# State-space part: the first group's convolutions and taps between the links of the first dt chain, and statistics of two groups ahead of the last residual

**Profile.** The page is one execution under the profiler, slowest core; times in us unless marked ns, Lnnn a source line. Parts: engine busy times, 40 slices in busy tenths (PEclk is TensorE's granted clock), DMA queues, the critical chain, the costliest instruction groups (busy, mean ns, idle before and its releaser), DMA issues. The chain is left out here.

```text
span 888.6 us, 16307 instructions
## 1 busy us (share of the span) xinstructions
PE 783.3 (88%) x5274; PEld 557.7 (63%) x5274; DVE 627.1 (71%) x1740; ACT 537.4 (60%) x1036; POOL 562.5 (63%) x899
## 2 busy tenths in 40 slices
PE   1379999999999895999748999999999999959997
PEld 1268888888888773666534456555555555546665
DVE  1356778777778643888665868988787776537885
ACT  2224443344344324989645878888888787728885
POOL 0266566666766611887632488769778866757785
PEclk9859999999999899999956999999999999979999
DMA  7411211111121100000000000000000000000112
GB/s 215 110 27 31 51 28 28 41 42 27 28 54 28 28 14 1 1 1 0 2 0 7 0 2 7 3 1 1 8 1 1 8 1 1 1 0 25 47 48 72
DMA packets 57740, 22.07 MB, mean 25 GB/s; under 512 B 20960, under 2 KB 57312, under 8 KB 57664
## 3 DMA queue, kind: packets, MB, share of 16 engines
q1 hardware_dynamic: 57664, 21.13, 9.2%
HBM read 11.49 MB, written 9.63 MB: 24 GB/s over the span
## 5 line engine op out<-in xcount | busy, mean ns | idle before, releaser
L1352 DVE SCALAR_TENSOR_TENSOR arena<-bank,convw_sb,arena 128x510 f32<-128x510 f32 (+2 forms) x192 | 142.6, 745 | 37.3 <-ACT arena L876 32.5
L644 POOL TENSOR_TENSOR arena<-arena 128x768 f32<-128x768 f32 x64 | 115.0, 1817 | 12.9 <-ACT arena L903 12.9
L621 POOL TENSOR_TENSOR arena<-ff,arena 128x512 f16<-128x512 f32 x64 | 73.7, 1161 | 23.1 <-ACT arena L844 21.0
L556 POOL TENSOR_TENSOR leaf_tmp<-leafV 32x14 f32<-32x14 f32 (+6 forms) x224 | 56.2, 251 | 33.0 <-DMA leafV<-LT_dram 17.8
L741 ACT ACTIVATE xn<-x_all,shift,rstd 128x128 f32<-128x128 f32 x136 | 55.6, 480 | 33.3 <-DVE shift L988 33.2
L1734 PE MATMUL bank<-xnT,win_sb 128*128 128x512 f32 x128 | 72.5, 651 | 3.2 <-DVE arena L1352 3.2
L839 ACT ACTIVATE ff<-bank 128x512 f32<-128x512 f32 x96 | 56.3, 586 | 30.9 <-PE bank L1645 30.7
L540 POOL TENSOR_TENSOR var_eps<-mv,eps_cols 128x4 f32<-128x4 f32 x34 | 7.6, 223 | 105.0 <-DVE mv L981 86.5
L748 ACT ACTIVATE ff<-bank 128x256 f32<-128x256 f32 (+2 forms) x80 | 34.0, 425 | 66.0 <-PE bank L1489 37.5
L560 POOL TENSOR_TENSOR leafV<-leafV,leaf_tmp 32x14 f32<-32x14 f32 (+6 forms) x224 | 62.6, 279 | 17.5
L897 ACT ACTIVATE arena<-bank 128x384 f32<-128x384 f32 x128 | 60.1, 491 | 21.9 <-PE bank L1750 21.7
(11 more groups left out here) (202 smaller groups left out, 2260.6 us busy)
## 6 DMA issues: line engine op xcount, KB each, us to landing
LT_dram<-arena SPq DMA_DIRECT2D x16, 256.0 KB, 2.4
ff<-R_dram SPq DMA_DIRECT2D x16, 256.0 KB, 2.9
out<-x_all SPq DMA_DIRECT2D x8, 512.0 KB, 3.2
x_all<-in_L_attn_a_x SPq DMA_DIRECT2D x7, 512.0 KB, 7.0
tab<-in_tables SPq DMA_DIRECT2D x1, 513.0 KB, 5.2
x_all<-in_L_attn_a_x SPq DMA_DIRECT2D x2, 256.0 KB, 3.1
R_dram<-tab SPq DMA_DIRECT2D x2, 256.0 KB, 2.7
leafV<-LT_dram SPq DMA_DIRECT2D x16, 32.0 KB, 2.6
```

What stands on the lines that cost most here:

```text
L556: nc.gpsimd.tensor_tensor(prod, V[:, s:s + 1, s + 1:LEAF].broadcast_to([leaf_rows, s, below]), V[:, 0:s, s:s + 1].broadcast_to([leaf_rows, ...
L621: nc.gpsimd.tensor_tensor(of_block(hl[u], j), hidT[u][:, j, :], of_block(hh[u], j), ALU.subtract).then_inc(hl_done[u], 1)
L644: nc.gpsimd.tensor_tensor(score[h], cb[g % 2], hgam[h], ALU.mult).then_inc(score_done, 1)
L1352: nc.vector.scalar_tensor_tensor(acc_of[:, :, s:SEQ], src_of[:, :, 0:SEQ - s], convw_sb[:, r, TAPS - 1 - s:TAPS - s], acc_of[:, :, s:SEQ], ...
```

**Starting point.**

| | before |
|---|---|
| median of 3 runs, us | 896.44 |
| lowest to highest, us | 891.09 to 898.82 |
| profiled execution: its own time, us | 890.48 |
| its span, us | 888.6 |
| PE busy, us (share) | 783.3 (88%) |
| DVE busy, us (share) | 627.1 (71%) |
| ACT busy, us (share) | 537.4 (60%) |
| POOL busy, us (share) | 562.5 (63%) |
| mean granted clock of TensorE | 0.944 |

**Task.**

```python
zxbcdt = hidden_states @ W_in                      # hidden_states: layer norm of x
z = zxbcdt[..., :D_INNER]
xBC = zxbcdt[..., D_INNER:D_INNER + CONV_DIM]
dt = zxbcdt[..., D_INNER + CONV_DIM:]
xBC = jax.nn.silu(_causal_dwconv(xBC, conv_w, conv_b))   # 4 taps along time
...
dt = jax.nn.softplus(dt + dt_bias)
A = -jnp.exp(A_log)
y = _ssd(x, dt, A, Bm, Cm) + x * D[None, None, :, None]
y = y.reshape(b, l, D_INNER)
y = y * jax.nn.silu(z)
y = y * jax.lax.rsqrt(jnp.mean(y * y, axis=-1, keepdims=True) + EPS) * norm_w
return y @ W_out
...
x = x + _L0_ffn_ref(_layernorm(x, axis=-1), ...)
x = x + _L0_attn_b_ref(_layernorm(x, axis=-1), ...)     # the state-space part
x = x + _L0_ffn_ref(_layernorm(x, axis=-1), ...)
```

**Modification.** On VectorE the preparation of the weights goes from behind the first feed-forward part into it, and the statistics of groups 2 and 3 stand ahead of its last `add_residual`. Pass 0 of `space_half` is gone: its parts stand among the links of the first dt chain on every engine. The layer norm of group 8 and the steps of group 7 are ahead of the loop too. ScalarE's Exp of `A_log` goes from ahead of the first feed-forward part to just ahead of the first quad's Exp. In pass 1 of ScalarE, `first_tap(1, 0)` and `first_tap(1, 1)` stand ahead of the decays; on TensorE the first `log_decay` of group 0 stands behind the step rows. GpSimd's `set_rows(0)` comes first, and `set_rows(1)` is in pass 1, ahead of `gated_y`.

```diff
@@ GpSimd
+                if e == 0:
+                    set_rows(1)
                 if e is not None:
                     gated_y(e, 0)
-            for g in range(2, LN_LEAD):
+            pool.wait_ge(x_done, done(2 * GROUPS - 2))
+            set_rows(0)
+            for g in range(2, LN_LEAD + 1):
                 ln_rstd_of(2 * GROUPS + g, g)
-                if g == QUAD + 1:
-                    pool.wait_ge(x_done, done(2 * GROUPS - 1))
-                    set_rows(0)
-            for h in range(SSD_HALVES):
+            for h in range(1, SSD_HALVES):
                 space_half(*ssd_half(h), quad_at(h, 2), quad_at(h, 3))
-                if h == 0:
-                    set_rows(1)
@@ ScalarE
-            nc.scalar.activation(aexp_row[:, :], alog_row[:, :], ACT.Exp).then_inc(aexp_done, 1)
             ffn(0)
...
-                    decay_of(e, 0, 1)
+                    if e > 0:
+                        decay_of(e, 0, 1)
                 if turn is not None:
                     feature_major_of(*turn, mid_bank[0])
+                if e == 0:
+                    first_tap(b, 0)
+                    first_tap(b, 1)
+                    decay_of(e, 0, 1)
...
             normalise_ahead(2)
             normalise_ahead(3)
+            first_tap(0, 0)
             feature_major_ahead(2)
             feature_major_ahead(3)
             normalise_ahead(4)
+            first_tap(0, 1)
+            nc.scalar.activation(aexp_row[:, :], alog_row[:, :], ACT.Exp).then_inc(aexp_done, 1)
+            feature_major_ahead(4)
             exp_of_quad(0)
-            for g in range(QUAD, LN_LEAD - 1):
-                feature_major_ahead(g)
-                normalise_ahead(g + 1)
-            feature_major_ahead(LN_LEAD - 1)
-            for h in range(SSD_HALVES):
+            normalise_ahead(5)
+            feature_major_ahead(5)
+            first_tap(0, 2)
+            normalise_ahead(6)
+            feature_major_ahead(6)
+            normalise_ahead(7)
+            feature_major_ahead(7)
+            first_tap(0, 3)
+            normalise_ahead(8)
+            exp_of_quad(1)
+            silu_z(0, 1)
+            silu_x(0, 1)
+            silu_z(0, 0)
+            for h in range(1, SSD_HALVES):
                 space_half(*ssd_half(h), quad_at(h, 0))
@@ VectorE
                 low_x(0, 0)
+                meanwhile()
                 ffn_half(0, 0, None)
...
                 ffn_half(1, PAIRS - 1, PAIRS - 1)
+                at_end()
                 add_residual(1, PAIRS - 1)
...
+            def first_stats():
+                stats_ahead(2)
+                stats_ahead(3)
+
+            ffn(0, weights_ready, first_stats)
...
-            stats_ahead(2)
-            stats_ahead(3)
             with_bias(0)
-            with_bias(1)
             shift_ahead(2)
             shift_ahead(3)
             stats_ahead(4)
+            with_bias(1)
+            taps(0, 0)
             stats_ahead(5)
             with_bias(2)
             shift_ahead(4)
             with_bias(3)
             softplus_begin(0)
             shift_ahead(5)
+            taps(0, 1)
             softplus_middle(0)
             softplus_series(0, 0, 6)
+            dve.wait_ge(aexp_done, 1)
+            nc.vector.tensor_scalar(aneg_row[:, :], aexp_row[:, :], -1.0, None, ALU.mult).then_inc(prep_done, 1)
+            dve.wait_ge(prep_done, INNER_BLOCKS + 5)
             softplus_end(0)
             stats_ahead(6)
-            shift_ahead(6)
-            stats_ahead(7)
             chunk_sums(0)
             diffs_first()
             running_sums(0)
             split_first()
+            shift_ahead(6)
+            stats_ahead(7)
+            taps(0, 2)
             shift_ahead(7)
-            for d in range(QUAD, DT_LEAD):
-                with_bias(d)
-            for h in range(SSD_HALVES):
+            stats_ahead(8)
+            with_bias(4)
+            with_bias(5)
+            shift_ahead(8)
+            taps(0, 3)
+            with_bias(6)
+            with_bias(7)
+            softplus_begin(1)
+            times_dt(0, 1)
+            softplus_middle(1)
+            for h in range(1, SSD_HALVES):
                 space_half(*ssd_half(h), [quad_at(h, stage) for stage in range(QUAD)])
@@ TensorE
-            for u in U:
-                pe.wait_ge(x_done, upto(2 * PAIRS, u))
-            pe.wait_ge(prep_done, INNER_BLOCKS + 5)
+            pe.wait_ge(x_done, upto(2 * PAIRS, 0))
...
-                    pe.wait_ge(pieces_in[e // QUAD % 2][e % QUAD], 16 * 2 * (e // QUAD // 2 + 1))
-                    log_decay(e, 0, 1)
+                    if e > 0:
+                        pe.wait_ge(pieces_in[e // QUAD % 2][e % QUAD], 16 * 2 * (e // QUAD // 2 + 1))
+                        log_decay(e, 0, 1)
...
+                if e == 0:
+                    pe.wait_ge(pieces_in[0][0], 16 * 2)
+                    log_decay(e, 0, 1)
+                    log_decay(e, 0, 0)
...
             of_token(0)
             of_token(1)
+            conv(0, 0)
             turn_ahead(2)
             turn_ahead(3)
             of_token(2)
             of_token(3)
+            conv(0, 1)
             turn_ahead(4)
             turn_ahead(5)
             pe.wait_ge(z_done, done(QUAD - 1))
             steps_to_rows(0)
+            conv(0, 2)
             turn_ahead(6)
             pe.wait_ge(chain_step, CSUM_AT)
             of_token(4)
             of_token(5)
+            conv(0, 3)
             turn_ahead(7)
             of_token(6)
+            of_token(7)
+            pe.wait_ge(z_done, done(DT_LEAD))
+            gate(0, 1)
             pe.wait_ge(xnT_done, done(2 * GROUPS + LN_LEAD - 1))
-            for h in range(SSD_HALVES):
+            pe.wait_ge(x_done, upto(2 * PAIRS, 1))
+            pe.wait_ge(prep_done, INNER_BLOCKS + 5)
+            for h in range(1, SSD_HALVES):
                 space_half(*ssd_half(h), quad_at(h, 2))
```

More of the change, by code:

```diff
@@ L920, in space_half @@
                     decay_of(e, 1, 1)
-                if b is not None:
+                if b is not None and e != 0:
                     first_tap(b, 0)
@@ L1135, in _, with ffn @@
             in_order(attention_half, ahead)
-            def ffn(run):
+            def ffn(run, meanwhile, at_end):
                 phase = 2 * run + 1
@@ L1201, in ffn, with weights_ready, stats_ahead, shift_ahead @@
                 ffn_half(1, PAIRS - 1, PAIRS - 1)
+                at_end()
                 add_residual(1, PAIRS - 1)
[L1204 to L1216, removed]
+            def weights_ready():
+                dve.wait_ge(later_in, 16 * LATER_DMAS)
+                for k in range(INNER_BLOCKS):
+                    nc.vector.tensor_scalar(wout_sb[:, k, :], wout_raw[:, k, :], normw_col[:, k:k + 1], None,
+                                            ALU.mult).then_inc(prep_done, 1)
+                nc.vector.tensor_copy(ident16[:, :], ident).then_inc(prep_done, 1)
+                for strip_at in (0, SEQ):
+                    nc.vector.tensor_copy(never16[:, strip_at:strip_at + P], never).then_inc(prep_done, 1)
+                nc.vector.tensor_copy(never16[:, P:SEQ], eye_zero[:, P:2 * P]).then_inc(prep_done, 1)
+            def stats_ahead(g):
+                stats_at(2 * GROUPS + g, g)
+            def shift_ahead(g):
+                shift_at(2 * GROUPS + g, g)
+            def first_stats():
+                stats_ahead(2)
+                stats_ahead(3)
+            ffn(0, weights_ready, first_stats)
             def add_residual(e):
@@ L1447, in _ @@
             split_first()
+            shift_ahead(6)
+            stats_ahead(7)
+            taps(0, 2)
             shift_ahead(7)
-            for d in range(QUAD, DT_LEAD):
-                with_bias(d)
-            for h in range(SSD_HALVES):
+            stats_ahead(8)
[9 more added lines that the diff above has]
+            for h in range(1, SSD_HALVES):
                 space_half(*ssd_half(h), [quad_at(h, stage) for stage in range(QUAD)])
-            ffn(1)
+            ffn(1, lambda: None, lambda: None)
         @block.tensor
@@ L1801, in space_half @@
                         transposes_of(*turn, mid_bank[0])
-                    log_decay(e, 0, 0)
+                    if e > 0:
+                        log_decay(e, 0, 0)
                 if b is not None:
```

**Outcome.** Run time stayed within half a per cent, down by 0.49%.

| | before | after |
|---|---|---|
| median, us | 896.40 (20 runs) | 890.73 (20 runs) |
| lowest to highest, us | 888.04 to 900.73 | 887.15 to 897.12 |
| ratio after / before, 95% interval | | 0.9951 (0.9929 to 0.9972) |
| profiled execution: its own time, its span, us | 890.48, 888.6 | 890.05, 888.3 |

The changed kernel is faster by 0.5%, 4.4 us by the ratio. The executions of either kernel spread over 10 to 13 us, and the two profiled ones lie 0.3 us apart in span, so the pair of traces doesn't show the difference of the medians; it shows where the work went.

A forecast was written before the change was run, and what follows sets the result against it. The prediction took handovers between engines to bound the stretch before the loop. Its terms gave 9 to 10 us less at the loop's entry, about 1 us of added work included, most reaching the end: 887 us, in 880 to 894.

The forecast's parts named there:

- the 9 to 10 that were forecast for this entry: At the loop's entry: 9 to 10 us less in sum, about 1 us for added first taps and convolutions included.
- Where the change acts: From the last residual of the first feed-forward part to the steady state-space loop: bound by handovers, not one engine's work.
- The first normalisation, forecast 4 us earlier: ScalarE's first normalisation, at 441.18 us before, should start near 437 with statistics and weight preparation done earlier: about 4 us.
- The end of the dt chain, forecast near 461 us: First dt chain, which ended at 466.26 us before: its end was put near 461.
- All four sets of taps were taken to fit into gaps for nothing: First group's four sets of taps, 2.3 us each, all move into gaps such as the 3.89 us at 447.55.
- times_dt, forecast at 479.5 to 480.5 us: The multiplication of convolution output by steps that closes the first half, at 489.36 us before: near 479.5 to 480.5.
- group 7's projection and the first z gate are still done in turn: Ahead of times_dt: these two stay serial at the low clock, the reason given for times_dt near 479.5 to 480.5 us.
- Most should reach the end: Most of the 9 to 10 us at the loop's entry reaches the end, the loop being dense with its work unchanged.
- The way to the other side: Taps delay the dt chain, the second half runs at low TensorE clock, losing the gain and more: 900 us; no separate chance.

**Why the gain was half of what was forecast.**

**The main cause of the measured outcome.** The kernel became 0.5% faster, 4.4 us, where 9.4 were forecast. The change took group 0's convolutions and taps out of the loop's first pass, and that stretch, from the first z gate to the loop's first residual, shrank from 48.0 to 43.5 us in the first trace of each kernel. But its order on VectorE made the first z gate itself 4.3 us later, counted from the last down projection of the feed-forward part (41.5 us before, 45.8 after). The shift of group 6's layer norm had stood ahead of the second part of the dt chain (458.96 us) and now stood behind it (466.00), so TensorE waited 6.87 us for it; and the bias of group 6's steps stood behind a set of taps, for which TensorE waited 2.86 us more. With nothing changed but VectorE's order there (this shift back in the chain, the biases of groups 4 and 6 ahead of taps, statistics of group 8 behind a bias; the better order, below) the waits were 3.29 and 0.36 us, the gate was back at 41.5 us, the loop's first residual came 5.7 us earlier than in the changed kernel, and the kernel took 887.5 us, a ratio of 0.9906 to before against the change's 0.9951. That is 8.4 us less than before, near the 9 to 10 that were forecast for this entry.

**Where the change acts.** It was said that handovers bind this stretch, not one engine's work. That held in part. With TensorE kept busy by needless matmuls its clock there rose from 0.58 to 0.90, and a group of dt projections took 0.95 us instead of 1.71; the first z gate came 2.8 us earlier and the loop's first residual 4.1, so the lengths of TensorE's instructions count there beside the handovers. The kernel gained only 0.9 us by the medians.

**The first normalisation, forecast 4 us earlier.** Too large. The first shift came 2.2 us earlier against the last down projection. It waited for VectorE's first bias, which is ahead of it in the order and waits for TensorE's first dt projection; and that projection starts 3.2 us behind the start of the last down projection in both kernels, 2.08 us of which no engine is named for after the change. With the bias elsewhere at most 0.7 us more would have come: GpSimd's two copies for `set_rows(0)`, which the change puts first, ran ahead of its reciprocal deviation (rstd) for group 2, which ended only at 439.45 us, though VectorE's statistics were done at 436.00. GpSimd's lines in the changed kernel:

```profile
434.47 3.73 POOL L637 CAST ff<-tab 128x2048 f16<-128x2048 f32 x2
...
438.44 1.01 POOL L543 TENSOR_TENSOR rstd<-var_eps,half_neg 128x4 f32<-128x4 f32 x1
```

With the early statistics alone taken back the first shift still came 1.7 us earlier than before, and the kernel took 891.9 us against 890.7, so they are worth about 1 us; the rest of the 2.2 us is that of the other moves, by which the preparation of the weights and the second bias no longer stand ahead of the shift.

**The end of the dt chain, forecast near 461 us.** It came at 466. All four sets of taps were taken to fit into gaps for nothing. The second set didn't: its first tap waits on ScalarE for a convolution that takes 2.06 us at the low clock, the chain's Exp stands behind that first tap, and the chain went on at 454.73 instead of 452.50. Counted from the last down projection, 1.8 of the forecast 5.3 us came: the chain began 1.3 us earlier, lost 2.2 at that set of taps, and won 2.7 behind it, where it no longer held group 6's shift and group 7's statistics. With the shift put back among the chain's last links that part took as long (11.1 us in both orders), so the shift's late place had won the chain nothing.

**times_dt, forecast at 479.5 to 480.5 us.** This is the main step that failed. It was reckoned that "group 7's projection and the first z gate are still done in turn"; in fact all four projections of the second quad were, as group 6's norm hadn't been made while the chain ran. times_dt came at 487.19, 3.5 us earlier than before instead of 9 to 10. In the better order it came 8.3 us earlier. A part of either move had no term in the forecast: in the kernel before, GpSimd's copies for `set_rows(1)` ran into the second chain's first link, which took 1.77 us there and 0.22 in the changed kernel, and the first taps stood right behind it. That is some 1.5 us, read from the trace and not tested alone. GpSimd's and VectorE's lines in the kernel before, then VectorE's in the changed one:

```profile
473.86 3.73 POOL L637 CAST ff<-tab 128x2048 f16<-128x2048 f32 x2
...
475.89 1.77 DVE L1248 SCALAR_TENSOR_TENSOR dt_nabs<-dt_z 128x64 f32<-128x64 f32 x1
```

```profile
481.58 0.22 DVE L1275 SCALAR_TENSOR_TENSOR dt_nabs<-dt_z 128x64 f32<-128x64 f32 x1
```

**"Most should reach the end".** In the changed kernel little of the 3.5 us was left at the first residual, 0.2 us in the first trace of each: times_dt came earlier, but TensorE had begun its unbroken run later and still had convolutions of the next group and the first decays to do, which before it had in part done while VectorE was busy with taps. In the better order the first residual was 5.7 us ahead of the changed kernel's and the last one 3.6, as passes inside the loop were longer, one of them 21.8 us instead of 20.2.

**The way to the other side.** This rival was that the taps hold up the chain and the second pass runs at the low clock, for 900 us. Both happened in small: the chain's middle was held up by 2.2 us, and the granted clock from 490 to 510 us was 0.83 where it had been 0.91, which is 1.6 us less of full clock in these 20 us (an estimate, 0.08 of 20). The time was 890.7 us, not 900; what each of the two took off the gain wasn't measured alone.

**What stays open.** The medians differ by 5.7 us and the ratio gives 4.4, more than the landmarks of the traces, which have the first residual of the changed kernel at 89.3 and 90.9 us and that of the kernel before at 89.5, 90.3 and 94.8 in the traces taken, the kernels with needless matmuls in the last attention pass among them. Single executions of one kernel differ by more than the change is worth, according to whether the last attention pass and the loop's first passes fall into the low clock. With that attention pass held at full clock by needless matmuls the kernel before gained 3.0 us and the changed one 1.1, which hints that a part of the measured gain is of that kind; the ratios' intervals overlap, so it isn't shown.

**What to carry to other kernels.**

When work is moved into the gaps of a serial chain, list for every engine what stood in those gaps already and who waits for it: here a shift and biases of 0.15 us each, put behind the filling, cost 4 us of 8. Count the forecast at the engine that will bind next (here the time at which TensorE may begin its unbroken run), not at the engine whose work was moved. And where single executions spread by 10 us, compare traces by landmarks that are counted from the last common point, and take several traces before believing one pair.

**What the runs showed of the hardware.**

- TensorE's clock was a source of the spread between executions of one kernel, which was 888 to 902 us. The same last attention pass ran at a granted clock of 1.00 (337 to 352 us) in one trace and of 0.61 in another of the same kernel, in both with waits of 0.51 to 1.56 us between its matmuls, and that cost 4 us. Among 23 other executions of the kernel before, the three shortest (890.95 to 891.47 us) had a mean granted clock of 0.953 to 0.954 and the three longest (899.61 to 900.60) one of 0.928 to 0.935. The Trainium skill, "TensorE: Matmul & The Clock Gate", section "HAM oscillation — how this bites in real kernels", tells of an array that goes back to the low clock again and again in a kernel's waits for transfers. The traces agree that the clock falls in a stretch with waits; here they are short waits for other engines, and the same waits brought the low clock in one execution and not in the other.
- GpSimd's copies of 128x2048 elements held up VectorE. In the changed kernel two ran from 503.90 to 507.63 us, and three links of the dt chain that began at 506.91 took 1.32 us together; the same links took 0.74 in the kernel before, when GpSimd was idle. It isn't the copy alone: three links beside a GpSimd operation on 128x512 elements took 1.68 us, in either kernel. GpSimd's and VectorE's lines in the changed kernel, then VectorE's in the kernel before:

```profile
503.90 3.73 POOL L637 CAST ff<-tab 128x2048 f16<-128x2048 f32 x2
...
506.91 1.32 DVE L1297 SCALAR_TENSOR_TENSOR dt_acc<-dt_acc,dt_w 128x64 f32<-128x64 f32 x3
```

```profile
506.38 0.74 DVE L1270 SCALAR_TENSOR_TENSOR dt_acc<-dt_acc,dt_w 128x64 f32<-128x64 f32 x3
```

  The Trainium skill, "SBUF — State Buffer", section "SBUF: two separate sides", has VectorE and GpSimd share one pair of ports under an exclusive lock, so that an instruction with two SBUF inputs waits for all of a GpSimd instruction that reads SBUF and began first. By that rule, the trace agrees: the links read two SBUF tiles each, and they ended 0.60 us behind the copies' end.
- Needless matmuls in the waits raised the granted clock from 0.58 to 0.90 in one stretch, and the first residual behind it came 4.1 us earlier, yet the kernel gained 0.9 us: in the profiled execution the low clock came later, inside the loop (0.50 from 595 to 605 us), and one pass there took 24.35 us instead of 20.23.
